# A third column of table rows fetched token by token on SyncE, with its addresses made a turn earlier and its sum moved to the front of the turn

**Profiler page.** One profiled execution on the slowest core, in us unless ns is written; L12 is line 12 of the kernel. 1 busy time (PEld: TensorE's weight loads), 2 busy tenths in 40 slices (PEclk: granted clock), 3 DMA queues, 4 the chain that ended last, 5 costly groups with the idle time before them and its releaser, 6 DMA issues. The chain is left out here.

```text
span 10360.3 us, 181070 instructions
## 1 busy us (share of the span) xinstructions
PE 7907.4 (76%) x39808; PEld 6152.5 (59%) x39808; DVE 5675.4 (55%) x35406; ACT 5372.4 (52%) x16589; POOL 7696.1 (74%) x8083
## 2 busy tenths in 40 slices
PE   5777777777777777777777777777777777877777
PEld 3565655656566556665565565566665655655565
DVE  5545555555556455555555564555555645555542
ACT  3455555555555555555555555555555555555553
POOL 5777777777777777777777777777777777777773
PEclk7888888888888888888888888888888888888987
DMA  3333333333333333333333333333333333333331
GB/s 112 108 108 108 108 109 108 108 109 108 108 109 108 109 109 108 108 109 108 109 108 109 108 108 109 108 108 109 108 109 109 108 109 108 108 109 108 108 108 47
DMA packets 458062, 1106.21 MB, mean 107 GB/s; under 512 B 149697, under 2 KB 198849, under 8 KB 456961
## 3 DMA queue, kind: packets, MB, share of 16 engines
q0 software_dynamic: 387072, 1057.48, 35.5%
q1 hardware_dynamic: 70080, 41.12, 1.4%
HBM read 1093.81 MB, written 4.19 MB: 106 GB/s over the span
## 5 line engine op out<-in xcount | busy, mean ns | idle before, releaser
L412 POOL DMA_INDIRECT ring<-table,idx_g x7400 | 7062.3, 954 | 2255.7 <-issue 2238.6
L480 PE MATMUL G<-ring,diag 128*128 128x256 f32 x16128 | 4752.9, 448 | 1274.7 <-DMA ring<-table,idx_g 932.6
L480 PEld LDWEIGHTS G<-ring,diag 128*128 128x128 f32 x16128 | 3447.2, 223 | 2245.4 <-DMA ring<-table,idx_g 1129.5
L795 ACT ACTIVATE diag<-ident,w_g 128x128 f32<-128x128 f32 x8192 | 2585.6, 390 | 1044.2 <-PE G L480 1039.7
L1092 DVE SCALAR_TENSOR_TENSOR junk<-iota,posf,ci 128x54 f32<-128x54 f32 x7680 | 1563.9, 269 | 11.2
L412 POOL DMA_INDIRECT ring<-table,idx_l x640 | 605.6, 946 | 195.0 <-issue 172.8
L1092 DVE DVE_READ_ACCUMULATOR junk<-iota,posf,ci 128x1 f32 x7680 | 604.0, 79 | 0.0
L1009 DVE FIND_INDEX8 topi<-top,sims 128x8 uint32<-128x128 f32 x2048 | 555.1, 281 | 0.0
L811 ACT ACTIVATE catt<-catt,cnm 128x128 f32<-128x128 f32 x1024 | 394.9, 387 | 181.4 <-DVE cnm L1175 179.5
L1006 DVE MAX8 top<-sims 128x8 f32<-128x128 f32 x2048 | 483.9, 276 | 8.7 <-ACT sims L741 6.2
L741 ACT ACTIVATE cq<-C 128x512 f32<-128x512 f32 x256 | 152.8, 597 | 608.8 <-PE C L538 550.3
(11 more groups left out here) (255 smaller groups left out, 11882.0 us busy)
## 6 DMA issues: line engine op xcount, KB each, us to landing
rows<-table SPq DMA_DIRECT2D x16384, 1.0 KB
ring<-table,idx_g POOLq DMA_INDIRECT x7400
ring<-table,idx_l POOLq DMA_INDIRECT x640
params_sb<-params SPq DMA_DIRECT2D x1, 6010.0 KB, 17.5
ax<-x SPq DMA_DIRECT2D x64, 64.0 KB, 2.6
aadj<-adj SPq DMA_DIRECT2D x64, 64.0 KB
cadj<-adj SPq DMA_DIRECT2D x64, 64.0 KB
out<-dres SPq DMA_DIRECT2D x64, 64.0 KB
```

Source lines behind the costliest of these rows:

```text
L412: pool.indirect_dma_start(out=m.ring[:, n % RING, k, :], out_offset=None, in_=dram["table"], in_offset=bass.IndirectOffsetOnAxis(ap=column ...
L480: last = pe.matmul(m.G0[:, 0:ROW], m.diag[:, groups_before(h, r) % DIAGS, k, :], m.rows[:, at, :] if by_row else m.ring[:, n % RING, k, :] ...
L795: last = act.activation(m.diag[:, before % DIAGS, k, :], m.ident[:, :], ACT.Copy, scale=m.w_g[:, at:at + 1])
```

**Starting point.**

- time, median of 3 runs: 10368.28 us (10365.53 to 10370.71)
- profiled execution, its own time: 10362.03 us
- its span, from first to last instruction: 10360.3 us
- GpSimd busy: 7696.1 us (74%), 8083 instructions
- TensorE matmul busy: 7907.4 us (76%), 39808 instructions
- VectorE busy: 5675.4 us (55%)
- ScalarE busy: 5372.4 us (52%)
- mean granted TensorE clock: 0.861
- one-token fetches by SyncE (rows<-table): 16384
- moved by DMA: 1106.21 MB, mean 107 GB/s

**Reference program.**

```python
q = (x @ Wq).reshape(b, n, HEADS, DIM) * DIM ** (-0.5)
kv_scores, indices = _pk(x, Wq_pk, pk_keys)        # FINAL_TOPK = 16 of 16*16 candidates per head
offsets = jnp.arange(HEADS, dtype=indices.dtype) * NUM_KV
ind = indices + offsets[None, None, :, None]
k = jnp.einsum('bnhk,bnhkd->bnhd', kv_scores, keys_table[ind])
v = jnp.einsum('bnhk,bnhkd->bnhd', kv_scores, values_table[ind])
sim = jnp.einsum('bihd,bjhd->bhij', q, k)          # then a causal softmax, times v, times Wo
...
```

**Patch.** The last group gives three columns to SyncE in place of two (BY_ROW goes from 2 to 3), so that GpSimd issues 125 gathers in a turn and SyncE 384 one-token fetches. The transpose of the chosen row numbers on TensorE moves from the front of the next turn to slot 58 of the turn that chose them, and VectorE turns them into byte addresses in slot 63, once SyncE has read the old ones. TensorE sums the fetched columns first in the next turn, ahead of the carried groups, and SyncE waits for that sum alone (row_used) before it starts to overwrite them.

```diff
@@ -73,8 +73,9 @@
 FOLD_KEYS, FOLD = 6, 14
 FINAL, FINAL_SLOTS = 36, 5
 VECTOR_HEADS = ()
-BY_ROW = 2
+BY_ROW = 3
 LOAD = 32
+ROW_SLOT = 58
 ROW_BYTES = 4 * ROW
 
 
@@ -119,7 +120,7 @@
 SIGNALS = """
 cols_in keys_in load_done const_done fold_row fold_mm fold_keys fold_out
 vector_steps scalar_steps
-row_ps row_idx row_in
+row_ps row_in row_loaded row_used
 early_idx hand_idx hand_w hand_h2T hand_kv
 a_x_in a_adj_in a_var a_rstd a_h a_hT_ps a_hTa a_scores a_alpha a_p a_pT_ps a_pT a_o a_h2
 a_h2T_ps a_h2T a_sim_ps a_sims a_wdiff a_wexp
@@ -381,9 +382,10 @@
             def fetch_rows(column, part):
 
                 tokens = slice(part * LOAD, (part + 1) * LOAD)
-                _, found = nc.values_load_multi_w_load_instructions(
+                loads, found = nc.values_load_multi_w_load_instructions(
                     m.row_idx[column:column + 1, tokens], engines=[mybir.EngineType.SP],
                     min_val=0, max_val=(HEADS * NK_HEAD - 1) * ROW_BYTES, skip_runtime_bounds_check_because="two key numbers and a head number")
+                loads[-1].then_inc(s["row_loaded"], 1)
                 for j, at in enumerate(found):
                     token = part * LOAD + j
                     sp.dma_start(m.rows[token:token + 1, column, :].bitcast(U8),
@@ -391,9 +393,8 @@
                         .then_inc(s["row_in"], 16)
 
             if do_g:
-                sp.wait_ge(s["row_idx"], 1)
                 if do_c:
-                    sp.wait_ge(s["g_carried"], CARRIED)
+                    sp.wait_ge(s["row_used"], 1)
                 for column in range(BY_ROW):
                     for part in range(128 // LOAD):
                         fetch_rows(column, part)
@@ -471,15 +472,18 @@
                         pe.wait_ge(s["a_sims"], k - 1)
                     pe.matmul((m.A1, m.A0)[k % 2][:, :], m.hand_a[:, 1, :], m.wsim[:, 512 * k:512 * (k + 1)],
                               start=True, stop=True).then_inc(s["a_sim_ps"], 1)
+                if slot == ROW_SLOT:
+                    pe.wait_ge(s["a_wdiff"], 1)
+                    transpose(m.A0[0:BY_ROW, 0:128], m.chosen[:, HEADS - 1, TOPK - BY_ROW:], 128)\
+                        .then_inc(s["row_ps"], 1)
 
             def sum_group(h, r, n):
 
-                for k in range(GROUP):
-                    at = k - (GROUP - BY_ROW)
-                    by_row = n == HEADS * GROUPS - 1 and at >= 0
+                gathered = GROUP - (BY_ROW if n == HEADS * GROUPS - 1 else 0)
+                for k in range(gathered):
                     last = pe.matmul(m.G0[:, 0:ROW], m.diag[:, groups_before(h, r) % DIAGS, k, :],
-                                     m.rows[:, at, :] if by_row else m.ring[:, n % RING, k, :],
-                                     start=(r == 0 and k == 0), stop=(r == GROUPS - 1 and k == GROUP - 1))
+                                     m.ring[:, n % RING, k, :],
+                                     start=(r == 0 and k == 0), stop=(r == GROUPS - 1 and k == gathered - 1))
                 return last
 
             def stage_g(slot):
@@ -689,10 +693,14 @@
                                          start=(q == 0), stop=(q == KC - 1))
                     last.then_inc(s["d_f_ps"], 1)
 
-            if do_g:
-                transpose(m.A0[0:BY_ROW, 0:128], m.chosen[:, HEADS - 1, TOPK - BY_ROW:], 128)\
-                    .then_inc(s["row_ps"], 1)
+            def sum_rows():
+                for column in range(BY_ROW):
+                    last = pe.matmul(m.G0[:, 0:ROW], m.diag[:, (HEADS * GROUPS - 1) % DIAGS, GROUP - BY_ROW + column, :],
+                                     m.rows[:, column, :], start=False, stop=False)
+                last.then_inc(s["row_used"], 1)
+
             if do_c:
+                sum_rows()
 
                 for n in range(IN_TURN, HEADS * GROUPS):
                     pe.wait_ge(s["gathered"][n % RING], gathered_by(c, n))
@@ -1111,6 +1119,12 @@
                     step(dve.reciprocal(m.wsum[:, :], m.wsum[:, :]))
                     step(dve.tensor_tensor(m.w_a[:, :].rearrange("p (h k) -> p h k", h=HEADS), m.fin[:, :, :],
                                            over(m.wsum[:, :], 128, HEADS, TOPK, 2), ALU.mult))
+
+                if slot == SLOTS - 1:
+                    dve.wait_ge(s["row_ps"], 1)
+                    if do_g:
+                        dve.wait_ge(s["row_loaded"], BY_ROW * 128 // LOAD)
+                    step(dve.tensor_scalar(m.row_idx[:, :], m.A0[0:BY_ROW, 0:128], float(ROW_BYTES), None, ALU.mult))
 
             def stage_g(slot):
                 n, second = divmod(slot - G_LAG, 2)
@@ -1314,9 +1328,6 @@
                 dve.wait_ge(s["hand_h2T"], 1)
             if do_g:
                 step(dve.tensor_copy(m.hand_g[:, :, :], m.hand_a[:, :, :]))
-            if do_g:
-                dve.wait_ge(s["row_ps"], 1)
-                dve.tensor_scalar(m.row_idx[:, :], m.A0[0:BY_ROW, 0:128], float(ROW_BYTES), None, ALU.mult).then_inc(s["row_idx"], 1)
             for slot in range(SLOTS):
                 if do_a:
                     stage_a(slot)
```

**Outcome.** Change in run time: +1.3%.

The changed kernel takes 10500.52 us (median of 4 runs, 10497.03 to 10505.92) against 10367.33 us before (4 runs, 10365.53 to 10370.71): ratio 1.0129, 95% interval 1.0111 to 1.0146, so 133 us slower. The profiled execution took 10499.57 us, with a span of 10497.8 us.

The account below looks back on a forecast made before the run. SyncE's loop was to bound the turn: 2.5 + 148.2 + 2.9 + 6.2 = 159.8 us against GpSimd's 158.6 now. That is 1.2 us more per turn, some 75 us in all: 10445 us, range 10365 to 10500.

Parts of the forecast that it names:

- GpSimd sets the pace before, and a gather is worth 1.25 us a turn: GpSimd's 126 gathers set the 158.6 us turn; one fewer saves 1.25 us, about 79 us over 63 turns, if nothing takes over.
- SyncE takes over and holds the barrier: SyncE's loop becomes 159.8 us against 158.6; GpSimd waits behind the barrier for its copied indices; slower, chance 0.72.
- Early addresses and an early sum save SyncE's wait for the carried sums: Before SyncE's first fetch: the 4.7 us wait goes, leaving 2.5 of the 7.2 us after cadj's issue.
- The size, 10445 us with a range up to 10500: Whole kernel: slower, 10445 us, range 10365 to 10500, from 1.2 us more per turn.
- 384 fetches take 148.2 us: SyncE's one-token fetches in a turn: 98.81 us for 256, so 148.2 us for 384.
- The other terms: SyncE's loop besides fetches: 2.5 us before them, 2.9 for the store (0.4 issue, 2.5 landing), 6.2 to the next cadj.
- 1.2 us more per turn, some 75 us in all: Turn length: SyncE's loop of 159.8 us against 158.6 now, giving the kernel's total loss.
- The 2.5 us that the prediction took for the landing store: End of SyncE's turn: after 0.4 us of issue, the output store takes 2.5 us to land before the barrier.
- The way to the other side: If SyncE's start or store costs some 2.5 us less, it hides under GpSimd: about 10290 us; chance of faster 0.17.

**Why the prediction was right in its mechanism and too small in its size.**

**The main cause.** The time went up because SyncE's own chain of work became the longest of the turn: 160.4 us against the 157.1 us that GpSimd needs with 125 gathers (the turn measured where SyncE had less to do); the turn of before took 158.6 us. With only the last 32 of the 384 one-token fetches left out, and everything else of the change kept, the kernel took 10284.1 us, 79 us less than before; with all 384 it took 10500.5 us, 133 us more than before.

**GpSimd sets the pace before, and a gather is worth 1.25 us a turn: right.** The forecast put it at about 79 us in all. It shows as soon as SyncE is short enough: with its last 32 fetches left out the kernel took 10284.1 us against 10362.7 us on the same chip. That this is 79 us to the microsecond is partly luck, as 14.1 us of waiting in the first turn are still in it, and the 7400 other gathers were 10.9 us shorter in sum than in the trace of before. The trace of the changed kernel shows the saving itself: 64 gathers fewer, 60.7 us of busy and 19.4 us of idle time, 80.1 us.

**SyncE takes over and holds the barrier: right.** It waited 17.4 us for TensorE at the end of a turn before and 0.2 us after, and GpSimd's gathers, without a gap before, waited 3.4 us per turn for the indices that are copied behind the barrier. The kernel followed SyncE nearly one to one: 8 fetches fewer in each turn shorten SyncE's round by 2.64 us and the kernel by 168 us, where 63 x 2.64 is 166 us.

**Early addresses and an early sum save SyncE's wait for the carried sums: right.** The forecast put it at 4.7 us per turn. With the third column but without these two steps the kernel took 10721.9 us, 359 us more than before, and SyncE waited 4.2 us per turn for these sums; the two steps together give back some 226 us, 3.6 us per turn. By themselves, with two columns, they change nothing (10367.0 us, ratio 1.0003).

**The size, 10445 us with a range up to 10500: too small.** Two steps failed.

- The prediction said that 384 fetches take 148.2 us, one and a half times the 98.81 us of 256. They took 149.62 us in a middle turn. The fetches go in blocks of 32, with an address load of 2.12 us ahead of each. The 98.81 us span 8 blocks but only 7 of these loads, as the first one comes ahead of the first fetch; 12 blocks span 11, not 10.5. Four more blocks at the 12.6 us that leaving one out took off are 50.4 us, which makes 149.2; the last 0.4 us stays open. The other terms were also off, those behind the fetches in the other direction: from the issue of the store to that of the next turn's cadj (the last transfer that SyncE issues ahead of the fetches) it took 7.84 us, not 9.1. The store had landed some 2.2 us after its issue began (0.39 us to issue, 0.6 us of waiting for the last fetched rows, 1.2 us more for the store), where the prediction had 2.9, and from there to cadj it was 5.6 us, not 6.2. Between fetches and store lay 0.2 us, and before the first fetch 2.6 to 2.8 us, not 2.5. Together the round is 160.4 us where the prediction had 159.8: about 0.6 x 62 = 37 us of the miss. That it is no more is luck: 1.4 us too little for the fetches and 1.3 us too much behind them nearly cancel.
- The prediction's "1.2 us more per turn, some 75 us in all" took every turn to be alike. In the first turn that gathers, GpSimd has 24 gathers fewer, since six groups were fetched a turn ahead, but SyncE has all its fetches. Before, its 99.12 us fitted under 102 gathers; with 149.97 us GpSimd waited 26.67 us. That is the other 25 us of the miss, after the one gather saved.

75 + 37 + 25 = 137 us; the spans differ by 137.5 and the medians by 133.

The 2.5 us that the prediction took for the landing store were those of one turn, and one above the mean: over the whole span of the kernel before, the 53 waits of SyncE for the store that the profile counts are 1.9 us each.

```profile
SPq L368 <- DMA out<-dres: 98.9, 53, 3.1
```

**The way to the other side: right in its condition, not in its size.** The prediction said that with SyncE's start or store some 2.5 us cheaper the kernel would fall to about 10290 us. With 2.64 us of SyncE's work taken away (the last 8 fetches of a turn left out) it took 10327.8 us: faster than before, but not by so much. SyncE's round was then still 160.4 - 2.6 = 157.8 us, 0.7 us over GpSimd's 157.1, so that GpSimd still waited 18.8 us in 18 of the turns, and 24.07 us in the first turn. With 12.6 us taken away (the last 32 left out) it was 10284.1 us.

**Issuing was the limit, not moving.** The 384 fetches take 149.6 of a turn's 160.4 us to issue, the address loads between them included, while the mean share of the DMA engines in one turn is 0.37 before and after. The Trainium skill, "DMA: Bandwidth & Descriptors", section "Issuing engines are not separate DMA queues", says that transfers started by different engines run on the same 16 DMA engines, and that starting them from several engines saves only the time of issuing, usually small beside the transfer. The unchanged share is in line with the first half, though it does not prove it. The time of issuing, which the second half calls usually small, is in sum over 384 small transfers the longest chain of this kernel.

**What to carry to other kernels.**

Before work is moved from the engine that limits to an idle one, add up the receiver's whole round, with what stands ahead of the work, between its blocks and behind it up to the barrier, and set it against the new, shorter round of the giver, in every kind of turn and not only in the middle ones. Here a column cost 1.25 us on GpSimd and 50 us on SyncE, and SyncE had room for some 374 of the 384 fetches in a middle turn (an estimate from the 160.4 - 157.1 us that it was over, at 0.33 us each): a move by whole columns is too coarse, and a part of a column is what such slack can hold. A step that shortens a chain is worth nothing while the chain has slack and its full length once it has none, so the same reordering measured no difference alone and some 226 us together with the third column. The end of the round deserves the same look: from the issue of the store to that of the next turn's first transfer (5373.92 to 5380.69 us) SyncE spent 6.8 us, of which its issue and the waits that the profile names are 3.5; the other 3.3 us are as much as it was over, and what it did in them stays open.

**What the runs showed of the hardware.**

- Reading 32 addresses from SBUF into SyncE's registers takes 2.12 us (median of 768), and the fetches behind it 0.33 us each (2.64 us for 8 of them): 12 loads are 25.4 of a turn's 160.4 us, about a sixth of SyncE's time. The Trainium skill, "DMA: Bandwidth & Descriptors", section "Latency and other measured facts", puts the floor of such a load at about 600 ns; for 32 values this case measured 2.12 us.
- Additional one-token fetches do not slow the gathers: with 384 fetches per turn a gather's mean is 954 ns, with 352 it is 953 ns and with 256 it is 954 to 955 ns.
- The store of 64 KB had landed some 1.8 us after SyncE was done with its issue where it followed the fetches directly (one turn), and SyncE's waits for it behind its issue were 1.9 us in the mean before the change, where it was issued after a pause; one turn read alone had 2.5 us.
